# A language-model tower: output gate on ScalarE, layer norm by statistics, division merged with the projection, VectorE's loop turned

### Which function is being tuned?

```python
def _expert(x, p):
    h = _ln(relu(x @ ew1 + eb1) @ ew2 + eb2, eg, ebeta)
    q, k, v = heads(split(h @ aiw + aib))             # 16 heads
    attn = softmax(einsum('bhqd,bhkd->bhqk', q, k) * SCALE)
    h = merge(einsum('bhqk,bhkd->bhqd', attn, v)) @ aow + aob
    hf = _lstm_dir(h, wif, whf, bf)                   # over all 2,048 steps
    hb = _lstm_dir(h[:, ::-1], wibk, whbk, bbk)[:, ::-1]
    ...                                               # gates, decoder, layer norm

def step(carry, xt):                                  # of _lstm_dir
    h, c = carry
    i, f, g, o = split(xt @ Wi + h @ Wh + b, 4)
    c = sigmoid(f) * c + sigmoid(i) * tanh(g)
    h = sigmoid(o) * tanh(c)
    return (h, c), h
```

### What does the change do?

In the LSTM the product `opened` (output gate times a constant) goes from VectorE to ScalarE, ahead of the seeding of PSUM with the next input; TensorE no longer waits for that seeding itself; VectorE's loop body starts at `finish` of direction 0 and ends behind the sum in `turn` of the next step's direction 0, with the first `turn` ahead of the loop and the last round behind it.

```diff
                         s = r * PE_STEPS + u
-                        pe.wait_ge(sems["seeded"][d], s + 2 * AHEAD)
                         pe.wait_ge(sems["state_made"][d], s + 1)
...
                                     nc.scalar.activation(gates[:, d, 3 * UNITS:], z[:, d, 3 * UNITS:], ACT.Tanh,
                                                          scale=1 / PRODUCT).then_inc(sems["gated"][d], 1)
+                                    act.wait_ge(sems["gated"][d], s * 2 + 1)
+                                    nc.scalar.activation(opened[:, d, :], gates[:, d, 2 * UNITS:3 * UNITS], ACT.Copy, scale=held[:, :])
                                     nc.scalar.activation(c.psum[:, d, 0:COLS],
...
-                            nc.vector.tensor_scalar(opened[:, d, :], gate(d, 2), held[:, :], None, ALU.mult).then_inc(dve_step[d], 1)
-                            dve.wait_ge(dve_step[d], s * OWN + 4)
...
+                def turn(d, s):
+                    dve.wait_ge(sems["z_made"][d], s + 1)
+                    nc.vector.transpose(turned[:, d, :], c.psum[:, d, 0:COLS]).then_inc(dve_step[d], 1)
...
+                def finish(d, s):
+                    dve.wait_ge(sems["gated"][d], s * 2 + 1)
+                    nc.vector.tensor_tensor(kept[:, d, :], gate(d, 1), cell[:, d, :], ALU.mult).then_inc(dve_step[d], 1)
...
+                        finish(0, s)
+                        turn(1, s)
+                        finish(1, s)
+                        if not (last and u == STEPS - 1):
+                            turn(0, r * STEPS + (u + 1))
+
+                turn(0, 0)
+                with dve.Fori(0, steps // STEPS - 1) as r:
+                    rounds(r, False)
+                rounds(steps // STEPS - 1, True)
```

In `expert_front`, `normalize` and `transpose_tiles` become one stage, with gain and offset applied by ScalarE as it copies the transposes out of PSUM:

```diff
+            def _(dve):
+                for i in range(TILES):
+                    nc.vector.bn_stats(stats[:, i, :], h[:, i, :]).then_inc(c.stepped, 1)
+                for i in range(TILES):
+                    dve.wait_ge(c.stepped, i + 1)
+                    nc.vector.bn_aggr(pair[:, i, :], stats[:, i, :]).then_inc(c.reduced, 1)
+                dve.wait_ge(c.reduced, TILES)
+                nc.vector.tensor_scalar(var[:, :], pair[:, :, 1], EPS, None, ALU.add).then_inc(c.vectored, 1)
+                dve.wait_ge(c.activated, 1)
+                nc.vector.reciprocal(std[:, :], std[:, :]).then_inc(c.vectored, 1)
+                dve.wait_ge(c.vectored, 2)
+                for i in range(TILES):
+                    nc.vector.tensor_scalar(h[:, i, :], h[:, i, :], pair[:, i, 0:1], std[:, i:i + 1], ALU.subtract,
+                                            ALU.mult).then_inc(c.scored, 1)
```

The softmax sums of a unit are now fetched, inverted and put back while attention goes on (`take`, `invert`, `give` in `full_attention`), the last unit's at its end; `merge_heads` replaces `divide_by_sums` and the dense stage behind it:

```diff
+                        if unit > 1 and m == INVERT_AT:
+                            invert(unit - 2)
...
+                for unit in (BLOCKS - 2, BLOCKS - 1):
+                    invert(unit)
...
+                    take(unit - 1)
+                give(BLOCKS - 2)
+                take(BLOCKS - 1)
+                give(BLOCKS - 1)
+                sp.wait_ge(c.stored, 16 * GH * BLOCKS)
...
+                for b in range(BLKS + 1):
+                    for g in range(GROUPS if b < BLKS else 0):
+                        j = GROUPS * b + g
+                        if j >= 4:
+                            pe.wait_ge(c.reduced, j - 3)
+                        nc.tensor.matmul(c.psum[:, j % 4, :], sel[:, :, :].rearrange("p h m -> p (h m)"),
+                                         oT[:, g, b * BLK:(b + 1) * BLK], start=True, stop=True).then_inc(c.multiplied, 1)
...
+                        for g in range(GROUPS):
+                            last = nc.tensor.matmul(c.psum[:, 4 + j % 4, :], wo[:, g, m * P:(m + 1) * P],
+                                                    oT[:, g, (b - 1) * BLK:b * BLK], start=(g == 0), stop=(g == GROUPS - 1))
```

More of the change, by code:

```diff
@@ L177, in normalize, with normalize_turned, _ @@
     c.clear()
+def normalize_turned(c, h, hT, norm, loads):
+    nc = c.nc
+    stats_dim, pair_dim = 6, 2
+    with ExitStack() as mem:
+        stats = c.sb(mem, "n_stats", [P, TILES, stats_dim])
+        pair = c.sb(mem, "n_pair", [P, TILES, pair_dim])
+        var = c.sb(mem, "n_var", [P, TILES])
+        std = c.sb(mem, "n_std", [P, TILES])
+        jobs = [(b, k) for b in range(BLKS) for k in range(KT)]
+        with nc.Block() as block:
+            @block.sync
+            def _(sp):
+                for to, frm in loads:
+                    sp.dma_start(to, frm).then_inc(c.loaded, 16)
+                sp.wait_ge(c.loaded, 16 * len(loads))
+            @block.vector
+            def _(dve):
[12 more added lines that the diff above has]
+                                            ALU.mult).then_inc(c.scored, 1)
+            @block.tensor
+            def _(pe):
+                for j, (b, k) in enumerate(jobs):
+                    pe.wait_ge(c.scored, 4 * (b + 1))
+                    for q in range(4):
+                        last = nc.tensor.transpose(c.psum[:, j, q * P:(q + 1) * P], h[:, 4 * b + q, k * P:(k + 1) * P], c.ident[:, :])
+                    last.then_inc(c.transposed, 1)
+            @block.scalar
+            def _(act):
+                act.wait_ge(c.vectored, 1)
+                nc.scalar.activation(std[:, :], var[:, :], ACT.Sqrt).then_inc(c.activated, 1)
+                act.wait_ge(c.loaded, 16 * len(loads))
+                for j, (b, k) in enumerate(jobs):
+                    act.wait_ge(c.transposed, j + 1)
+                    nc.scalar.activation(hT[:, k, b * BLK:(b + 1) * BLK], c.psum[:, j, :], ACT.Identity,
+                                         scale=norm[:, 0, k:k + 1], bias=norm[:, 1, k:k + 1])
+        c.clear()
@@ L747 @@
 PROB_SLOTS = 12
+INVERT_AT = 24
 LEAD = 14
@@ L782, in expert_front @@
                 halves = v4[:, :, :, :].rearrange("p i h d -> p (i h d)").rearrange("p (x i n) -> p x i n", x=2, i=TILES)
-                h, squares = halves[:, 0, :, :], halves[:, 1, :, :]
+                h = halves[:, 0, :, :]
                 w1, b1 = c.sb(m2, "f_w1", [P, W]), c.sb(m2, "f_b1", [P, KT])
-                w2, rows = c.sb(m2, "f_w2", [P, KT, W]), c.sb(m2, "f_rows", [P, 3, W])
+                w2, rows = c.sb(m2, "f_w2", [P, KT, W]), c.sb(m2, "f_rows", [P, W])
                 hid = c.sb(m2, "f_hid", [P, KT, T])
@@ L789, in expert_front @@
                 loads = [(w1[:, :], a["enc_w1"][e]), (b1[:, :], a["enc_b1"][e]), (w2[:, :, :], a["enc_w2"][e])]
-                loads += [(rows[:, j, :], wide(a[n][e])) for j, n in enumerate(("enc_b2", "enc_g", "enc_beta"))]
+                loads += [(rows[:, :], wide(a["enc_b2"][e]))]
                 dense_features(c, lambda k, b: xT[:, b * BLK:(b + 1) * BLK], lambda k, m: w1[:, m * P:(m + 1) * P], 1, KT,
@@ L794, in expert_front @@
                 dense_tokens(c, lambda k, i: hid[:, k, i * P:(i + 1) * P], lambda k, n: w2[:, k, :], KT, [W],
[L795 to L800, removed]
+                             lambda i, n: h[:, i, :], plus=lambda i, n: rows[:, :])
+                normalize_turned(c, h, hid, norm,
+                                 [(win[:, :, :], a["attn_in_w"][e]), (bin_[:, :], wide(a["attn_in_b"][e])),
+                                  (bqk[:, :], a["attn_qk_b"][e]), (norm[:, :, :], a["enc_norm"][e])])
                 balance_heads(c, win, bin_, bqk, norm)
@@ L806, in expert_front @@
         wi, bi = c.sb(mem, "f_wi", [P, 2, KT, GATES]), c.sb(mem, "f_bi", [P, 2, GATES])
[L807 to L810, removed]
         loads = [(wo[32 * h:32 * h + HD, :, :], a["attn_out_w"][e][:, h, :, :].rearrange("g d n -> d g n")) for h in range(GH)]
[L813 to L817, removed]
+        merge_heads(c, oT, wo, bo, hT, loads + [(bo[:, :], a["attn_out_b"][e])],
+                    [(wi[:, d, :, :], a["lstm_wi_" + way][e]) for d, way in enumerate("fb")]
+                    + [(bi[:, d, :], wide(a["lstm_b_" + way][e])) for d, way in enumerate("fb")])
         input_projections(c, hT, wi, bi, zx, e)
@@ L859, in input_projections, with merge_heads @@
         c.clear()
-def divide_by_sums(c, oT, loads):
+def merge_heads(c, oT, wo, bo, hT, loads, later):
     nc = c.nc
-    CUT = GROUPS * T // 32
     with ExitStack() as mem:
         sel = c.sb(mem, "d_sel", [P, GH, 32])
[L868 to L871, removed]
         with nc.Block() as block:
@@ L882, in _ @@
             def _(sp):
-                for h in range(GH):
-                    sp.dma_start(sums[32 * h:32 * h + 32, :], rows[h]).then_inc(c.loaded, 16)
+                sp.wait_ge(c.vectored, 1)
                 for to, frm in loads:
+                    sp.dma_start(to, frm).then_inc(c.loaded, 16)
+                for to, frm in later:
                     sp.dma_start(to, frm).then_inc(c.loaded_odd, 16)
[L887 to L890, removed]
+                sp.wait_ge(c.loaded_odd, 16 * len(later))
             @block.tensor
@@ L894, in _ @@
                 pe.wait_ge(c.pooled, 2)
[L895 to L900, removed]
+                for b in range(BLKS + 1):
```

(82 more changed lines are left out.)

### What did one profiled run look like?

The page is one execution under the profiler, slowest core; times in us unless marked ns, Lnnn a source line. Parts: engine busy times, 40 slices in busy tenths (PEclk is TensorE's granted clock), DMA queues, the critical chain, the costliest instruction groups (busy, mean ns, idle before and its releaser), DMA issues. The chain is left out here.

```text
span 15359.1 us, 1234531 instructions
## 1 busy us (share of the span) xinstructions
PE 13390.0 (87%) x551472; PEld 9604.6 (63%) x551472; DVE 10389.7 (68%) x42306; ACT 5778.6 (38%) x21940; POOL 943.3 (6%) x4275
## 2 busy tenths in 40 slices
PE   6999599797997978999999999999999999999965
PEld 5556322223223227888888888888888888888832
DVE  4885695793966946666666666666666666666612
ACT  3224284482762832333333333333333333333321
POOL 0000000000000000010010010100101001010000
PEclk8998799898998989999999999999999999999988
DMA  0000101102002020000000000000000000000011
GB/s 5 17 20 1 22 1 47 30 1 71 6 17 60 1 76 13 10 9 8 10 11 10 7 11 10 11 8 8 11 10 11 7 10 11 10 10 8 7 35 36
DMA packets 226460, 254.40 MB, mean 17 GB/s; under 512 B 35920, under 2 KB 202305, under 8 KB 217921
## 3 DMA queue, kind: packets, MB, share of 16 engines
q1 hardware_dynamic: 213280, 219.53, 5.0%
q10 hardware_dynamic: 6144, 12.60, 0.5%
q0 software_dynamic: 6688, 17.84, 0.4%
HBM read 138.16 MB, written 84.97 MB: 15 GB/s over the span
## 5 line engine op out<-in xcount | busy, mean ns | idle before, releaser
L1367 PE MATMUL banks<-l_wh,l_state 128*16 128x128 f16 x524288 | 8047.9, 219 | 824.5 <-DVE l_state L1439 637.9
L1367 PEld LDWEIGHTS banks<-l_wh,l_state 128*16 128x16 f16 x524288 | 7369.6, 90 | 1502.8 <-DVE l_state L1439 780.0
L1388 ACT ACTIVATE l_gates<-l_z 128x24 f32<-128x24 f32 x4096 | 912.1, 223 | 4913.6 <-DVE l_z L1424 4895.6
L985 DVE TENSOR_REDUCE r_best<-banks 128x2 f32<-128x1024 f32 x2048 | 2400.2, 1218 | 52.1 <-PE banks L978 28.0
L1197 ACT ACTIVATE t_probs<-banks 128x512 f32<-128x512 f32 x4096 | 2122.5, 605 | 379.0 <-PE banks L1148 373.2
L1427 DVE TENSOR_TENSOR l_kept<-l_gates,l_cell 128x8 f32<-128x8 f32 x4096 | 685.4, 167 | 1195.8 <-ACT l_gates L1388 1195.8
L1422 DVE STREAM_TRANSPOSE l_turned<-banks 128x128 f32<-128x128 f32 x4096 | 1296.3, 316 | 284.7 <-PE banks L1367 180.8
L1435 DVE TENSOR_TENSOR l_state<-l_opened,l_squashed 128x8 f16<-128x8 f32 x4096 | 805.0, 197 | 823.9 <-ACT l_squashed L1396 823.0
L1453 POOL COPY l_past<-l_h 128x8 f32 x4096 | 809.2, 198 | 7999.7 <-DVE l_state L1439 7999.3
L1148 PE MATMUL banks<-g_qs,g_ks 49*128 49x512 f16 x4096 | 1241.7, 390 | 55.7 <-ACT t_probs L1197 37.4
L1396 ACT ACTIVATE l_squashed<-l_cell 128x8 f32<-128x8 f32 x4096 | 855.7, 209 | 1087.4 <-DVE l_cell L1431 1087.4
(11 more groups left out here) (262 smaller groups left out, 7952.8 us busy)
## 6 DMA issues: line engine op xcount, KB each, us to landing
projections<-p_stage SPq DMA_DIRECT2D x128, 512.0 KB, 3.2
l_xin<-projections SPq DMA_DIRECT2D x1024, 64.0 KB
g_qs<-r_turned SPq DMA_DIRECT2D x1024, 0.2 KB
hidden_states<-l_past POOLq DMA_DIRECT2D x128, 128.0 KB, 3.3
b_past<-hidden_states SPq DMA_DIRECT2D x16, 1024.0 KB
m_weights<-in_L_ffn_w SPq DMA_DIRECT2D x192, 64.0 KB, 1.8
g_qs<-f_oT SPq DMA_DIRECT2D x96, 64.0 KB, 2.8
g_ks<-f_oT SPq DMA_DIRECT2D x96, 64.0 KB, 3.6
```

The source lines that it names most:

```text
L985: return c.nc.vector.tensor_reduce(self.best[:, unit % 2, 2 * m:2 * m + 2], c.psum[:, 4 + 2 * (m % 2):6 + 2 * (m % 2), :], AX, ALU.max)
L1367: last = nc.tensor.matmul(c.psum[32 * j:32 * j + ROWS * HALVES, d, 0:COLS], state[:, d, at:at + ROWS * HALVES], wh[:, part, d, e, k, first ...
L1388: nc.scalar.activation(gates[:, d, 0:3 * UNITS], z[:, d, 0:3 * UNITS], ACT.Sigmoid, scale=1 / PRODUCT).then_inc(sems["gated"][d], 1)
```

### How fast was the old version?

| | us |
|---|---|
| median of 3 runs | 15357.05 |
| lowest, highest | 15346.48, 15367.13 |
| profiled execution, its span | 15360.74, 15359.1 |
| TensorE busy | 13390.0 (87%) |
| VectorE busy | 10389.7 (68%) |
| ScalarE busy | 5778.6 (38%) |
| LSTM's matmuls (line 1367): busy, idle before them | 8047.9, 824.5 |
| row maxima (line 985): VectorE busy | 2400.2 |

### Did it help?

Run time went down by 3.4%.

The changed kernel takes 14832.63 us (median of 4 runs, 14805.26 to 14861.06) against 15356.80 us, a ratio of 0.9659 with a 95% interval of 0.9639 to 0.9679: 524 us faster, where about 217 had been forecast.

What follows compares the result with a forecast made beforehand. The prediction took the LSTM to bound the kernel, at 2.16 us for each of 4,096 half-steps. Its terms, 130 us from the LSTM and 88 from the experts, made 218 us less: 15,140 us, range 15,010 to 15,280.

Steps and rivals of the forecast that it cites:

- Dropping the output-gate scaling from VectorE buys nothing by itself.: LSTM half-step: the scaling ends at 10002.71 and VectorE then waits 0.20 us more for ScalarE's tanh, so no gain.
- Perhaps 30 more since TensorE has one wait less a half-step.: LSTM, TensorE's matmuls: no longer waiting for the seeding was to save perhaps 30 us.
- 512 rounds give 100 us: LSTM, VectorE's loop end: 0.20 us a round, hidden in the wait for the gates once moved behind the sum.
- the 74.5 us released by TensorE: LSTM: part of VectorE's 121.5 us idle before the transposes in 4,000 us, put down to TensorE, not the loop's end.
- should about fit: LSTM, ScalarE: the scaling, ahead of the seeding, was to fit the 0.26 us in which tanh waited for the cell.
- the way to a slower kernel: LSTM: ScalarE's added work holds tanh back 0.1 us a half-step, costing 400 us, about 15,540 us; slower 0.08.
- I estimate 18 us, so 22 us an expert: Experts' normalisation and transposes: from 40 us to 18 with about three passes for nine, 88 us in all.
- I count zero net: The division: its round trip still runs once behind the last unit and small reciprocals join VectorE's busy attention; no gain.

### Why was the prediction wrong?

The direction was right; the time, forecast at 15,140 us and not below 15,010, came out at 14,833. The main cause of the measured outcome is two second waits that the change removes from the LSTM's chain, one on VectorE and one on TensorE, each of which put instructions of its own between a result and the work that needs it: each removed alone shortened the LSTM by 182 and by 134 us, of the 369 us that the LSTM and the 520 us that the profiled execution lost.

- *"Dropping the output-gate scaling from VectorE buys nothing by itself."* This step failed. That the instruction was hidden behind tanh was true: with it on ScalarE, but a wait kept in its place, the kernel took 15345.94 us against 15347.38 before. But the wait for its result goes with it, and without that wait the kernel took 15160.40 us, and the product started 0.24 us after the start of tanh and not 0.31. The forecast looked at which wait ended last and took the other as free. The rows it rested on held the clue: tanh ended at 10002.81 and the product that waited for it started at 10002.91, 0.10 us later, while ScalarE had started tanh 0.03 us after the end of the cell's sum (10002.57 to 10002.60). In between, the kernel before has an instruction that only waits (EVENT_SEMAPHORE, 4,096 of them); the changed kernel has none there, and both handoffs take 0.03 us.
- *The Trainium skill on this.* The page "Perfetto Trace Analysis", section "Identifying Dependency Chains", says that an instruction which waits on several engines may have EventSemaphore instructions inserted ahead of it for the additional conditions. The trace agrees: the kernel before has 4,096 of them on the line of VectorE's second wait, and the price was 0.07 us a half-step.
- *"Perhaps 30 more since TensorE has one wait less a half-step."* The mechanism was right and the term mis-sized: removed alone, this wait gave 15207.50 us, 140 less than before (134 in the LSTM's trace). The first matmul came 0.05 us after the state's write, where it had been 0.14 to 0.15 in one direction and 0.10 on the mean in the other. The seeding was long done then; that there were two waits still cost this time between state and matmul.
- *"512 rounds give 100 us"* for VectorE's loop, turned so that its branch falls into the wait for the gates: the size came out near, by luck. Turned alone, the kernel took 15258.04 us, 89 less (83 in the LSTM's trace, 0.16 us a round). But the forecast split VectorE's 121.5 us idle before the transpositions the wrong way. It took the 74.5 us released by TensorE as TensorE's and the other 47 as the loop's end; with the loop turned alone the 74.5 us were gone and the rest had grown to 89.2. The loop's end had held up the first transposition of each round by 0.32 us, and the 83 us are about half of that.
- *ScalarE's added work "should about fit".* Right: tanh starts 0.20 us after the cell's sum starts, before and after, and 0.04 us a half-step is left in which it waits. So the way to a slower kernel, tanh held back, didn't occur.
- *"I estimate 18 us, so 22 us an expert"* for the normalisation: right; 16.6 us in place of 40.0, 94 us in four experts.
- *"I count zero net"* for the division: mis-sized. From the end of attention to the input projections it went from 62.4 to 54.9 us, 30 us in four experts. The round trip of the last unit's sums does stay on the path, as forecast, but a stage's end fell away, the reciprocal went from 1.75 to 0.25 us, and the weights' loads and clearing went under other work; what each of these gave was not measured apart.

Added up, the three LSTM parts alone give 182 + 134 + 83 = 399 us, and together 369. Some of the 30 is counted twice: with the loop turned alone, 480 half-steps had the shorter handoff behind tanh already, and the moved scaling gives them the same; 480 x 0.07 = 34 us is an estimate of the most that this can make. Whether it is the whole of the missing 30 us was not tried.

### What carries over to other kernels?

In a chain of short instructions over several engines, count the waits of each link, not only its instructions: measure from the end of the releasing instruction to the start of the released one, and where that exceeds the shortest handoff in the same trace, look for a second wait there; the list of instructions on the wait's line shows whether one that only waits stands in the chain. Drop a wait that another one already implies (the state needs a tanh that ScalarE computes after the seeding), or move the work that needs it to the engine whose semaphore is waited for anyway. The gain shows even where the moved instruction was hidden.

### What was not expected of the hardware?

- Two waits ahead of one VectorE instruction came out as an instruction that only waits, ahead of it. Where that one held the wait that ended last, for tanh, it started 0.04 us after the end of tanh, and the product 0.07 us later; with one wait the product started 0.03 us after tanh. With the two waits swapped it held, in one of the two directions, the wait that was met early, and three quarters of the products there started 0.03 us after tanh.
- On TensorE the second wait cost 0.09 us in one direction and 0.04 on the mean in the other, though the seeding was long done.
- Swapping VectorE's two waits changed the time by 93 us (15362.96 to 15270.13) with nothing added or removed; swapping TensorE's by 17 only, though it took 0.09 us from one direction's handoff.
- Sixteen aggregations of statistics went through VectorE in 1.15 us, 0.07 us each from start to start, though one is listed with 148 ns.
- The same scaling of 128x8 elements takes 226 ns on VectorE and 301 ns on ScalarE.
